# A transformer block with adaptive norms: another order in the last pair of heads, and gate and up of two batches in products of 512 columns

### Which function is being tuned?

```python
def _L0_attn_ref(hidden_states, Wq, Wk, Wv, Wo):          # 16 heads of 128, 4 batches of 256 tokens
    q, k, v = (hidden_states @ W, split into heads, for W in (Wq, Wk, Wv))
    scores = jnp.einsum('bhqd,bhkd->bhqk', q, k) * SCALING + mask   # window of 64, 16 global tokens
    attn = jax.nn.softmax(scores, axis=-1)
    return (attn @ v, heads joined) @ Wo

def _L0_ffn_ref(x, w_gate, w_up, w_down):                 # 256 -> 1024 -> 256
    gated = jax.nn.silu(x @ w_gate.T) * (x @ w_up.T)
    return gated @ w_down.T

x = L0_attn_hidden_states                                 # (4, 256, 256)
mod = (_silu(L0_c) @ L0_wmod).reshape(4, 6, 1, -1)
sa, ca, ga, sb, cb, gb = (mod[:, i] for i in range(6))    # ga, gb: size at least 0.25, sign kept
h = _layernorm(x) * (1 + ca) + sa
x = x + ga * _L0_attn_ref(h, Wq, Wk, Wv, Wo)
h = _layernorm(x) * (1 + cb) + sb
x = x + gb * _L0_ffn_ref(h, w_gate, w_up, w_down)
```

### Which lines change?

In the last pair of heads the order of every engine's work is another. On GpSimd the two gatings of batches 2 and 3 come before the fifth normalise instead of after the seventh and eighth, the second root inside the pair, the last weight split at its end. The sixth chunk (V) goes from unit 5 to unit 7 and stands there ahead of the attending; on ScalarE the rows of the second norm go from unit 5 to unit 6, affine and rounding from unit 6 to unit 7, ahead of the exponentials; on VectorE the added outputs, the statistics and the lo part stand ahead of the softmax's reciprocal. In the feed-forward part batches 0 and 1 keep their groups. Batches 2 and 3 are taken together: a group is one block of 128 hidden columns for 512 tokens, so that gate and up are products of 512 columns. `down` of batches 2 and 3 follows the last such group.

```diff
     if last_pair:
-        return ([0], [1], [2], [3], [4], [5], [], [])[i], 0
+        return ([0], [1], [2], [3], [4], [], [], [5])[i], 0
...
                 split_o(pair, base + 2)
                 normalise(n0 + 3, 3)
+                add_gated(2)
+                add_gated(3)
                 normalise(n0 + 4, 4)
                 split_ffn(pair, 1, base + 3)
                 ln2_root(0)
                 normalise(n0 + 5, 5)
+                normalise(n0 + 6, 6)
+                ln2_root(1)
+                normalise(n0 + 7, 7)
                 split_ffn(pair, 2, base + 4)
-                normalise(n0 + 6, 6)
-                add_gated(2)
-                normalise(n0 + 7, 7)
-                add_gated(3)
...
-            ln2_root(1)
             gated_rest(0)
...
+            def gate_up_pair(m):
+
+                g = 2 * GROUPS + m
+                pe.wait_ge(hT_ready, 2 * B)
+                pe.wait_ge(gated_done, g - 1)
+                for kind in range(2):
+                    for k in range(KT):
+                        col = (kind * KT + k) * F + m * P
+                        last = halves(pe, gu_banks[g % 2][kind][:, :], [w[:, col:col + P] for w in wffn_s],
+                                      [t[:, k, HALF:2 * HALF] for t in hT], k == 0, k == KT - 1)
+                    last.then_inc(gu_ready, 1)
...
+                    if i == 7:
+                        chunk(last_chunks + 5, pair, 1, 5)
                     attend(n - 2, c0 if i % 4 > 1 else c0 - CHUNKS, (i - 2) % UNITS)
                     transpose_probs(n - 1, i - 1)
                     if i == 6:
                         transpose_rows(1, 0)
-                    for c in chunks_of(i, False, True)[0]:
+                    for c in chunks_of(i, False, True)[0] if i < 7 else ():
                         chunk(last_chunks + c, pair, 1, c)
...
+            def down_pair(tiles):
+
+                for t in tiles:
+                    ps_bank, at = down_bank[NT // 2 + t]
+                    for m in range(NM):
+                        g = 2 * GROUPS + m
+                        pe.wait_ge(gated_lo, g + 1)
+                        col = 2 * KT * F + m * D
+                        last = halves(pe, ps_bank[:, at:at + D],
+                                      [gated_slot(p, g)[:, t * P:(t + 1) * P] for p in (0, 1)],
+                                      [w[:, col:col + D] for w in wffn_s], m == 0, m == NM - 1)
+                last.then_inc(down_ready, 1)
...
-            for b in range(1, B):
-                for j in range(GROUPS):
-                    gate_up(b, j)
-                    if j == 1 and b < B - 1:
-                        down(b - 1, (0, 1))
-                    if j == 2 and b < B - 1:
-                        pe.wait_ge(haff_ready, B + b + 1)
-                        transpose_rows(1, b + 1)
+            gate_up(1, 0)
+            gate_up(1, 1)
+            pe.wait_ge(haff_ready, B + 2)
+            transpose_rows(1, 2)
+            down(0, (0, 1))
+            pe.wait_ge(haff_ready, B + 3)
+            transpose_rows(1, 3)
+            gate_up(1, 2)
+            gate_up(1, 3)
+            gate_up_pair(0)
+            gate_up_pair(1)
+            down(1, (0, 1))
+            for m in range(2, NM):
+                gate_up_pair(m)
             pe.wait_ge(outp_added, B * PAIRS)
-            down(B - 2, (0, 1))
+            down_pair((0, 1))
             for t in range(2):
                 pe.wait_ge(y_ready, 2 * t + 2)
-                down(B - 1, (t,))
+                down_pair((2 + t,))
...
+                    if i == 7:
+                        affine(1, 0)
+                        round_h(1, 0)
                     exps(n, i)
-                    if i == 5:
+                    if i == 6:
                         ln2_rows(0)
+                    if i == 7:
+                        chunk_copy(c_base + 5, 1, 5)
                     oT_unit(pair, i - 2)
                     pT_copy(n - 1)
-                    if i == 6:
-                        affine(1, 0)
-                        round_h(1, 0)
...
                 gate_tanh(g)
-                if j == 2 and b < B - 1:
-                    affine(1, b + 1)
-                    round_h(1, b + 1)
+                if g in (2, 6):
+                    affine(1, 1 if g == 2 else 3)
+                    round_h(1, 1 if g == 2 else 3)
                 round_gated(g)
-                if j == 0 and 0 < b < B - 1:
-                    ln2_rows(b + 1)
+                if g in (4, 5):
+                    ln2_rows(g - 2)
+                if g == 5:
+                    affine(1, 2)
+                    round_h(1, 2)
...
                     mask_scores(n, i)
+                    if i in (4, 6):
+                        add_last_output((i - 4) // 2)
+                    if i == 7:
+                        ln2_stats(1)
+                        h_lo(1, 0)
                     invert_sums(n, i)
+                    if i == 7:
+                        chunk_rest(c_base + 5, 1, 5)
                     oT_rest(pair, i - 2)
                     pT_rest(n - 1)
-                    if i in (4, 6):
-                        add_last_output((i - 4) // 2)
                     if i == 4:
                         ln2_stats(0)
-                    if i == 7:
-                        h_lo(1, 0)
...
-                ln2_stats(1)
...
-                if j == 2 and b < B - 1:
-                    h_lo(1, b + 1)
-                    dve.wait_ge(down_ready, b)
-                    finish(2 * b - 2, 2)
+                if g in (5, 6):
+                    h_lo(1, g - 3)
+                if g in (6, 10):
+                    dve.wait_ge(down_ready, 1 if g == 6 else 2)
+                    finish(0 if g == 6 else 2, 2)
```

More of the change, by code:

```diff
@@ L954, in _ @@
             for g in range(2, B * GROUPS):
-                b, j = g // GROUPS, g % GROUPS
                 gate_tanh(g)
-                if j == 2 and b < B - 1:
-                    affine(1, b + 1)
-                    round_h(1, b + 1)
+                if g in (2, 6):
+                    affine(1, 1 if g == 2 else 3)
+                    round_h(1, 1 if g == 2 else 3)
                 round_gated(g)
-                if j == 0 and 0 < b < B - 1:
-                    ln2_rows(b + 1)
+                if g in (4, 5):
[3 more added lines that the diff above has]
+                    round_h(1, 2)
         @block.vector
```

### What does the profiler show before the change?

How to read it: one execution, slowest core, us unless ns; L and a number is a source line. 1 busy time by engine, 2 the same in 40 slices (tenths; PEclk the granted TensorE clock), 3 DMA queues, 4 the chain that set the end, 5 groups by cost and what they waited for, 6 DMA issues and landing times.

```text
span 397.3 us, 8613 instructions
## 1 busy us (share of the span) xinstructions
PE 383.4 (96%) x2840; PEld 359.5 (90%) x2840; DVE 248.1 (62%) x750; ACT 204.7 (52%) x548; POOL 197.4 (50%) x314
## 2 busy tenths in 40 slices
PE   7999999999999999999999999999997599999996
PEld 5869998999999999999999999999996499999996
DVE  5857666666666666666666666666675647252543
ACT  3566556555555555556555565555554434343420
POOL 2439772663455356425644643565584726422340
PEclk9999999999999999999999999999998889999999
DMA  7700005103000301030020003010100000000001
GB/s 242 278 1 1 28 19 209 29 2 115 5 26 0 119 0 26 2 117 16 10 97 22 26 0 119 0 26 0 41 0 2 0 2 0 2 28 0 29 2 53
DMA packets 7092, 16.82 MB, mean 42 GB/s; under 512 B 792, under 2 KB 1952, under 8 KB 6944
## 3 DMA queue, kind: packets, MB, share of 16 engines
q1 hardware_dynamic: 7072, 16.56, 12.6%
HBM read 15.50 MB, written 1.06 MB: 42 GB/s over the span
## 4 chain that ended last, share of the span: by engine, by line
PE 92%; DVE 3%; DMA 1%; ACT 1%; POOL 1%; issue 1%; SPq 0%; DVEq 0%
PE bank L203 28%; PE bank L204 28%; PE bank L205 28%; PE bank L600 2%; PE bank L597 2%; PE bank L598 2%; DMA wmod_sb<-in_wmod 1%; PE bank L599 1%; PE bank L515 1%; DVE hT_lo L1007 1%; PE bank L539 1%; PE bank L507 0%; DVE x_all L1097 0%; DVE acc L1094 0%; ACT oT_hi L893 0%
## 5 line engine op out<-in xcount | busy, mean ns | idle before, releaser
L869 ACT ACTIVATE prob<-prob,nmax 128x176 f32<-128x176 f32 (+1 forms) x128 | 59.9, 469 | 84.5 <-DVE nmax L1071 84.5
L311 POOL TENSOR_TENSOR prob<-prob,rinv 128x176 f32<-128x176 f32 x64 | 30.7, 480 | 123.4 <-DVE rinv L1079 123.3
L1085 DVE TENSOR_TENSOR pT_lo<-bank,pT_hi 128x432 fp32r<-128x432 f32 x64 | 38.9, 608 | 28.4 <-ACT pT_hi L875 28.0
L203 PE MATMUL bank<-hT_hi,wqk_hi 128*128 128x512 f32 x124 | 51.8, 417 | 0.4 <-POOL wqk_lo L368 0.4
L1059 DVE TENSOR_TENSOR qkT_lo<-bank,qkT_hi 128x512 fp32r<-128x512 f32 x64 | 43.7, 684 | 8.8 <-ACT qkT_hi L862 8.8
L205 PE MATMUL bank<-hT_hi,wqk_lo 128*128 128x512 f32 x124 | 48.6, 392 | 0.0
L204 PE MATMUL bank<-hT_lo,wqk_hi 128*128 128x512 f32 x124 | 48.5, 391 | 0.0
L875 ACT ACTIVATE pT_hi<-bank 128x432 fp32r<-128x432 f32 x64 | 33.9, 530 | 22.2 <-PE bank L600 22.2
L1071 DVE CUSTOM_DVE_ANT_0 prob<-bank,mask_sb 128x176 f32<-128x176 f32 (+1 forms) x128 | 43.6, 378 | 0.3
L862 ACT ACTIVATE qkT_hi<-bank 128x512 fp32r<-128x512 f32 x64 | 38.0, 595 | 10.3 <-PE bank L205 8.9
L203 PE MATMUL bank<-hT_hi,wffn_hi 128*128 128x256 f32 x128 | 37.8, 296 | 4.6 <-DVE hT_lo L1007 4.6
(11 more groups left out here) (143 smaller groups left out, 1224.4 us busy)
## 6 DMA issues: line engine op xcount, KB each, us to landing
wqk_raw<-in_wattn SPq DMA_DIRECT2D x7, 512.0 KB, 4.5
wffn_raw<-in_wffn SPq DMA_DIRECT2D x8, 384.0 KB, 3.2
wv_raw<-in_wattn SPq DMA_DIRECT2D x8, 256.0 KB, 4.6
wo_raw<-in_wattn SPq DMA_DIRECT2D x8, 256.0 KB, 2.7
wmod_sb<-in_wmod SPq DMA_DIRECT2D x3, 512.0 KB, 6.1
gates_bc<-gates_scratch SPq DMA_DIRECT2D x1, 1024.0 KB, 4.4
out<-acc SPq DMA_DIRECT2D x8, 128.0 KB, 1.9
wqk_raw<-in_wattn SPq DMA_DIRECT2D x2, 256.0 KB, 3.6
```

What stands on the lines that cost most here:

```text
L203: pe.matmul(psum, a_hi, b_hi, start=first, stop=False)
L311: pool.tensor_tensor(prob[:, r, 0, 0:REACH], prob[:, r, 0, 0:REACH], rinv[:, r, 0:1].broadcast_to([P, REACH]), ALU.mult)
L869: act.activation(p, p, ACT.Exp, bias=nmax[:, i % 2, t:t + 1], scale=-1.0, accum_out=rsum[:, i % 2, t:t + 1]).then_inc(exp_done, 1)
L1085: dve.tensor_tensor(lo, pT_bank[:, 0:S + REACH], f(hi), ALU.subtract).then_inc(pT_lo, 1)
```

### What were the times without the change?

| | |
|---|---|
| median of 3 runs | 399.77 us (399.1 to 400.02) |
| profiled execution | 399.07 us, span 397.3 us |
| mean granted TensorE clock | 0.986 |
| TensorE busy | 383.4 us, 96% of the span |
| VectorE, ScalarE, GpSimd busy | 62%, 52%, 50% |
| chain that ended last | TensorE 92%, VectorE 3%, DMA, ScalarE and GpSimd 1% each |

### What was predicted before the run?

The prediction took TensorE to set the time and summed 3 us of idle, 2.5 us of clock and 1 us of wider products, less 0.7 us at the end, to 5.8 us saved: 393.5 us, between 390.3 and 397.3.

### Did it help?

New time over old: 0.9827, so faster.

The kernel after takes 392.69 us (median of 4 runs, 391.79 to 392.97) beside 399.44 us for the kernel before in the same comparison: 6.75 us less, a ratio of 0.9827 with a 95% interval of 0.9804 to 0.985. Its profiled execution has a span of 390.9 us and a mean granted clock of 0.996.

A forecast was written before the change was run, and what follows sets the result against it.

The forecast's parts named there:

- TensorE bounds the kernel, and it stands still because of the order in other engines' lists: TensorE, busy 96% of the span, waits 2.91 us (output projection, ScalarE's list) and 4.57 us (first gate products, VectorE's list).
- New waits of about 1.7, 1.6 and 1.2 us: TensorE, last pair: new gaps at the fifth normalise, behind the root and before the gate products; 7.5 - 4.5 = 3 us saved.
- Some 2.5 of 3.5 us come back from the clock: Around the two old gaps: about 3.5 us lost to the lower clock, some 2.5 us regained, no gap being as long.
- GpSimd's two gatings open waits, and some of that might hide behind other work: Ahead of the fifth normalise: 5 us of gating against some 1.4 us of slack; some more gained if the delay hides.
- Products of 512 columns save 1 us, and the end loses 0.7 us: Feed-forward: 96 products replace 192, about 0.01 us each, 1 us saved; down waits for the last rounding, 0.7 us lost.
- The way to a slower kernel: Gating opens gaps as long as before, clock down as long, end wait 1 to 2 us: about 401 us; slower 0.07.

### Why was the prediction right: a nearly correct sum, with the clock sized too small?

The main cause: the new order of the last pair of heads took two waits of TensorE apart, 2.91 us before the output projection and 4.57 us before the first gate products, and put three short ones of 1.41, 1.53 and 0.80 us there. That saves 3.74 us of idle time, and the clock no longer falls behind them. With the last pair's order changed alone the kernel took 392.41 us, like the whole change with 392.69 us (before: 399.0 to 399.4 us). With the old order kept and the two waits filled with products that nobody reads, it took 396.32 us: 2.7 us less than before by the medians, though TensorE's own work stood still as before, since the clock stayed at 1.00.

What the clock is worth is read better from the traces, as executions differ at their start. Behind the first wait 14 products took 3.16 us before and 1.79 us after, behind the second 24 products 5.28 us and 2.96 us: 3.7 us, and 3.7 us as well with the waits filled. The idle time with 3.74 us, the clock with 3.7 us and the feed-forward part with 0.3 us make about 7.8 us. From the same chunk to the end the kernel after is 7.34 us shorter; the rest of 0.4 us is not placed. At the start, where its clock was at the lower level for 3.4 us, the profiled execution of the kernel after had lost 0.94 us, so that the spans differ by 6.4 us; the medians differ by 6.75 us. The forecast of about 6 us came so near in part by luck: it took the idle time 0.7 us and the clock 1.2 us too small, and knew nothing of the loss at the start.

Point by point:

- **TensorE bounds the kernel, and it stands still because of the order in other engines' lists: right.** With ScalarE's rows of the second norm put back ahead of its copy of oT, one line of the whole change, the kernel took 397.47 us: a wait of 4.30 us came up, and by ratios 5.3 us were lost. With VectorE's lo part and statistics put back behind the softmax's parts of the last unit it took 394.25 us, with a wait of 2.16 us; by ratios that is 1.9 us, with intervals that overlap a little. Prices of moves undone one at a time need not add up, since each wait hides others: with the rows put back, the one of 1.53 us vanished.
- **New waits of about 1.7, 1.6 and 1.2 us, two behind GpSimd's gatings and its root and one before the gate products, 3 us of idle saved: right in place, somewhat too long.** They were 1.41, 1.53 and 0.80 us, so 3.74 us were saved.
- **Some 2.5 of 3.5 us come back from the clock: this term of the sum was mis-sized.** What the clock cost was sized rightly (3.7 us by the traces), but the forecast left a rest of it behind the new waits. None was there: the granted clock from 300 to 322 us was 1.00, after 0.77 before, and all of it came back. That is the profiled execution; the shortest of the four, with 391.79 us, had a mean granted clock of 0.991 instead of 0.996, and where it was lower there is not known. With VectorE's lo part put back, 15 gate products behind a wait of 2.16 us ran 0.21 us apart, where they start 0.12 us apart at the full level. The granted clock was 0.50 from 305 to 310 us in the kernel with a wait of 4.30 us. The Trainium skill says in "TensorE: Matmul & The Clock Gate", section "What's actually happening", that "the default state is throttled, and activity releases the throttle"; the trace agrees, with 0.50 at the end of that wait and 1.00 again in the work from 311.5 us on.
- **GpSimd's two gatings open waits, and some of that might hide behind other work: the first half right, the second in part.** With the gatings put back behind the last normalise both waits of 1.41 and 1.53 us vanished and the kernel took 391.29 us, by ratios 1.2 us less than with the whole change (the intervals overlap). A part of the price is taken by a wait of 1.15 us on oT_lo that stood behind them. So of the 2.94 us of these two waits about 1.2 us is what the move costs, and the change probably holds a move that costs a little.
- **Products of 512 columns save 1 us, and the end loses 0.7 us: right in the sum, off in the parts.** A product of 512 columns starts 0.2275 us before the next (12 of them take 2.73 us, 359.75 to 362.48), two of 256 columns 0.24 us: 96 times 0.0125 us make 1.2 us. Two waits came, not one: 0.36 us at the end before `down` of batches 2 and 3, and earlier 0.48 us before a transposing of rows, which was not foreseen: the rows of batch 2 are transposed one group earlier in TensorE's list than before, ahead of ScalarE. Net 0.4 us (0.33 us by the traces, from the end of the first 24 gate products to the end of the kernel); with the feed-forward part changed alone the kernel took 398.8 us, a ratio of 0.9992 (0.9981 to 1.0002), which can't be told from no change.
- **The way to a slower kernel (5 us of gating open gaps as long as the old ones, with the clock down as long): did not come about.** The four operations of the two gatings took 5.66 us, and the first normalise behind them started 4.3 us later, counted from the same chunk (at 301.32 us, at 296.12 us before); but TensorE had other work for most of the time, and its longest wait was 1.53 us.

The timeline of the kernel after shows the spacing of two products of 512 columns, 359.75 to 359.98 us, at the full clock:

```profile
359.75 0.40 PE L203 MATMUL bank<-hT_hi,wffn_hi 128*128 128x512 f32 x1
359.98 0.39 PE L204 MATMUL bank<-hT_lo,wffn_hi 128*128 128x512 f32 x1
```

Which share each of the remaining moves has (the V chunk in the last unit, the added outputs ahead of the reciprocal) was not tried.

### What carries over to other kernels?

Where TensorE is busy for nearly the whole span, look for its few long waits, and ask in which engine's list the releaser stood behind something that could wait: here one line, moved by a unit, is worth 5 us once the root that it waits for comes late. Count such a wait twice, once as idle time and once as work at the lower clock behind it: here the two were alike, 3.7 us each by the traces. Three short waits of 3.74 us in sum left the clock up, while a single one of 2.91 us cost 1.4 us more behind it. And try each move of a reordering alone, since a good one can carry a bad one along. Compare traces from a common point too, as the start of an execution can differ by as much as a move is worth.

### What did the runs show of the hardware?

The lo part of the second norm on VectorE, 512 elements per partition out of two tensors in SBUF, took 1.74 us before and 0.66 us after. The timeline of the kernel before shows a gating of GpSimd beside it; in the kernel after none runs there:

```profile
314.32 1.26 POOL L387 TENSOR_TENSOR acc<-acc,gates_bc 128x512 f32<-128x512 f32 x1
314.39 1.74 DVE L1007 TENSOR_TENSOR hT_lo<-haff,hT_hi 128x512 fp32r<-128x512 f32 x1
```

```profile
310.85 0.66 DVE L1044 TENSOR_TENSOR hT_lo<-haff,hT_hi 128x512 fp32r<-128x512 f32 x1
```

GpSimd's operation started first and kept its 1.26 us; VectorE's ended 0.55 us behind it. The same instruction took 1.77 and 1.75 us in the two other kernels with the old order of the last pair, where a gating runs beside it, and 0.66 to 0.68 us in all with the new one. So about 1 us of the old wait of 4.57 us was GpSimd's, though it stood in no list ahead of VectorE. The Trainium skill says in "SBUF — State Buffer", section "Who interferes with whom", that a VectorE instruction with two inputs in SBUF contends with a GpSimd instruction that reads SBUF, and that the one issued first goes through; the trace agrees, with 1.74 us beside 0.66 us.

The other surprise is the clock. In the last pair of the profiled executions TensorE went on at the lower level of 1.2 GHz behind waits of 2.16, 2.91, 4.30 and 4.57 us (products of 256 columns 0.21 us apart), and at 2.4 GHz behind waits of 0.80, 1.41 and 1.53 us (0.12 us apart). The length of a wait does not decide it alone, though: at the start of the kernel after the granted clock was at the lower level from 10.3 to 13.7 us, behind a wait of 0.56 us, and in the kernel before it stayed at 1.00 behind waits of 0.73 and 0.55 us.
